# First expert stage of a two-layer block: every expert on every token, changed to tokens' rows sent by expert into padded tiles

## The diff under test

The first expert stage gets the form of the second. The routed features leave `experts`, which keeps the three shared chunks. GpSimd sends each token's row four times (once for each chosen expert, two copies of the rows with numbers in the last column), with 64 indirect DMAs, into 80 padded tiles; the slots are blanked first. Each tile is then loaded, turned, multiplied in plain float32 by its expert's matrices (the 176 hidden features as two halves of 88), and its outputs are sent to their tokens. At the end all four outputs of a token are loaded, weighted and added to x. `ffn1` is unchanged but for two groups of semaphores that are now made by the program and passed to both stages.

```diff
+                    if sent:
+                        dve.tensor_scalar(chosen[:, :, :], rank[:, :, :], TOPK0 - 0.5, None, ALU.is_lt).then_inc(chosen_ready, 1)
                     dve.scalar_tensor_tensor(s[:, :, :], rank[:, :, :], TOPK0 - 0.5, s[:, :, :], ALU.is_lt, ALU.mult).then_inc(weights_ready, 1)
+                    dve.wait_ge(weights_ready, 1)
                 else:
                     dve.wait_ge(prob_ready, 1)
...
-CHUNKS0 = [(P, True)] * (F0 // P) + [(P, False), (P, False), (SHID0 - 2 * P, False)]
-
-
-def ffn0(nc, x_sb, xnT, ident, comb_dram, w):
-    n_all = F0 + SHID0
...
-        wt = Weights(sc, CHUNKS0, 2, False, False)
-        wt.piece_loads = 2
...
-        routing(nc, "route0", xnT, ident, w["Wg"].rearrange("(h p) e -> p h e", p=P), comb_dram, True, load)
-        experts(nc, "ffn0", x_sb, xnT, comb_dram, HID0, ACT.Silu, wt, load_piece)
...
+CHUNKS0 = [(P, False), (P, False), (SHID0 - 2 * P, False)]
+
+TILES0 = TOK * TOPK0 // P + E
+SLOTS0 = TILES0 * P
...
+def ffn0(nc, x_sb, xr, xnT, ident, rows_dram, outs_dram, w, rows_stored, yo_stored):
+    with scope(nc, "r0") as rc:
+        w13 = rc.sb("w13", [P, CH, E, 2 * HID0])
+        w2 = rc.sb("w2", [HH0, 2, E, D])
+        blank = rc.sb("blank", [P, 8, D + 1])
+        sent = Sent(rc, TOPK0, TILES0)
+        routed_loaded = rc.sem("routed_loaded")
+        blank_set = rc.sem("blank_set")
+        rows_blank = rc.sem("rows_blank")
+        numbered = rc.sem("numbered")
+        copied = rc.sem("copied")
+        with scope(nc, "w0") as sc:
+            wt = Weights(sc, CHUNKS0, 2, True, False, 2)
+            wt.piece_loads = 3
+            def load(sp):
+                for p in range(2):
+                    f0, f1 = F0 + p * 2 * P, min(F0 + (p + 1) * 2 * P, F0 + SHID0)
+                    for dst, src in ((wt.raw1[p], w["W1"]), (wt.raw3[p], w["W3"])):
+                        sp.dma_start(dst[:, :, 0:f1 - f0], src[:, f0:f1].rearrange("(h p) f -> p h f", p=P)).then_inc(wt.arrived[p], 16)
+                    if p == 0:
+                        sp.dma_start(wt.raw2[p][:, :, :], w["W2"][f0:f1, :].rearrange("(k p) c -> p k c", p=P)).then_inc(wt.arrived[p], 16)
+                    else:
+                        sp.dma_start(wt.raw2[p][0:f1 - f0, 0, :], w["W2"][f0:f1, :]).then_inc(wt.arrived[p], 16)
+                sp.wait_ge(blank_set, 2)
+                for j in range(SLOTS0 // (8 * P)):
+                    sp.dma_start(rows_dram[j * 8 * P:(j + 1) * 8 * P, :].rearrange("(p r) c -> p r c", p=P), blank[:, :, :]).then_inc(rows_blank, 16)
+                for j, src in enumerate((w["W1"], w["W3"])):
+                    for h in range(CH):
+                        sp.dma_start(w13[:, h, :, j * HID0:(j + 1) * HID0],
+                                     src[h * P:(h + 1) * P, 0:F0].rearrange("p (e f) -> p e f", e=E)).then_inc(routed_loaded, 16)
+                for i in range(2):
+                    sp.dma_start(w2[:, i, :, :], w["W2"][0:F0, :].rearrange("(e i q) c -> q i e c", e=E, i=2)[:, i, :, :]).then_inc(routed_loaded, 16)
+            def number(pool, k):
+                return pool.iota(xr.bitcast(I32)[:, :, k % 2, D], [[P * TOPK0, NT]], base=k, channel_multiplier=TOPK0)
+            def set_up(pool):
+                pool.memset(blank[:, :, :], 0.0).then_inc(blank_set, 1)
+                for k in range(2):
+                    number(pool, k).then_inc(numbered, 1)
+                pool.wait_ge(blank_set, 1)
+                pool.memset(blank.bitcast(I32)[:, :, D], NOWHERE).then_inc(blank_set, 1)
+            def parts(act):
+                act.activation(xr[:, :, 1, 0:D], xr[:, :, 0, 0:D], ACT.Copy).then_inc(copied, 1)
+            def send(pool):
+                pool.wait_ge(rows_blank, 16 * (SLOTS0 // (8 * P)))
+                pool.wait_ge(sent.slot_ready, 1)
+                pool.wait_ge(copied, 1)
+                for k in range(TOPK0):
+                    if k >= 2:
+                        pool.wait_ge(rows_stored[k % 2], 16 * NT)
+                        number(pool, k).then_inc(numbered, 1)
+                    pool.wait_ge(numbered, max(k + 1, 2))
+                    for t in range(NT):
+                        pool.indirect_dma_start(rows_dram, bass.IndirectOffsetOnAxis(ap=sent.slot[:, k, t:t + 1], axis=0), xr[:, t, k % 2, :], None,
+                                                bounds_check=SLOTS0 - 1, oob_is_err=False).then_inc(rows_stored[k % 2], 16)
+            sent.set_up, sent.parts = set_up, parts
+            routing(nc, "route0", xnT, ident, w["Wg"].rearrange("(h p) e -> p h e", p=P), None, True, load, sent=sent)
+            experts(nc, "ffn0", x_sb, xnT, None, P, ACT.Silu, wt, None, send=send)
+        with scope(nc, "q0") as sc:
+            NX, NY, NB = 8, 4, 4
...
+            N = TILES0
+            with nc.Block() as block:
+                @block.sync
+                def _(sp):
+                    def load_rows(n):
+                        if n >= NX:
+                            sp.wait_ge(x_turned, n - NX + 1)
+                            m = n - NX
+                            sp.wait_ge(yo_stored[m % NY], 16 * (m // NY + 1))
+                        sp.dma_start(xg[n % NX][:, :], rows_dram[n * P:(n + 1) * P, :]).then_inc(xg_loaded[n % NX], 16)
+                    for i in range(2):
+                        sp.wait_ge(rows_stored[i], 16 * NT * TOPK0 // 2)
+                    for n in range(N):
+                        load_rows(n)
+                    for i in range(NY):
+                        sp.wait_ge(yo_stored[i], 16 * (N // NY))
+                    for t in range(NT):
+                        if t >= NB:
+                            sp.wait_ge(added, (t - NB + 1) * TOPK0)
+                        sp.dma_start(back[t % NB][:, :, :], outs_dram[t * P:(t + 1) * P, :].rearrange("p (k c) -> p k c", k=TOPK0)).then_inc(back_loaded[t % NB], 16)
+                @block.gpsimd
+                def _(pool):
+                    back_to = outs_dram.rearrange("t (k c) -> (t k) c", k=TOPK0)
+                    for n in range(N):
+                        pool.wait_ge(xg_loaded[n % NX], 16 * (n // NX + 1))
+                        pool.wait_ge(yo_out, n + 1)
+                        pool.indirect_dma_start(back_to, bass.IndirectOffsetOnAxis(ap=xg[n % NX].bitcast(U32)[:, D:D + 1], axis=0), yo[n % NY][:, :], None,
+                                                bounds_check=TOK * TOPK0 - 1, oob_is_err=False).then_inc(yo_stored[n % NY], 16)
+                @block.tensor
+                def _(pe):
+                    def turn(n):
+                        pe.wait_ge(xg_loaded[n % NX], 16 * (n // NX + 1))
+                        if n >= 2:
+                            pe.wait_ge(xT_out, n - 1)
+                        for c in range(CH):
+                            mm = pe.transpose(px[n % 2][:, c * P:(c + 1) * P], xg[n % NX][:, c * P:(c + 1) * P], ident[:, :])
+                        mm.then_inc(x_turned, 1)
+                    def up(n, e):
+                        pe.wait_ge(xT_out, n + 1)
+                        if n >= 2:
+                            pe.wait_ge(hid_done, n - 1)
+                        for c in range(CH):
+                            mm = pe.matmul(pu[n % 2][:, 0:2 * HID0], xT[n % 2][:, c, :], w13[:, c, bass.ds(e, 1), :].rearrange("p o f -> p (o f)"),
+                                           start=(c == 0), stop=(c == CH - 1))
+                        mm.then_inc(up_ready, 1)
+                    def turn_hidden(n):
+                        pe.wait_ge(hid_done, n + 1)
+                        if n >= 2:
+                            pe.wait_ge(hT_out, n - 1)
+                        for i in range(2):
+                            mm = pe.transpose(ph[n % 2][0:HH0, i * P:(i + 1) * P], hid[n % 2][:, i * HH0:(i + 1) * HH0], ident[:, :])
+                        mm.then_inc(h_turned, 1)
+                    def down(n, e):
+                        pe.wait_ge(hT_out, n + 1)
+                        if n >= 2:
+                            pe.wait_ge(yo_out, n - 1)
+                        for i in range(2):
+                            mm = pe.matmul(py[n % 2][:, 0:D], hT[n % 2][:, i, :], w2[:, i, bass.ds(e, 1), :].rearrange("p o c -> p (o c)"),
+                                           start=(i == 0), stop=(i == 1))
+                        mm.then_inc(y_ready, 1)
+                    pe.wait_ge(routed_loaded, 16 * 6)
+                    turn(0)
+                    owners = {}
+                    for n in range(N + 2):
+                        if n < N:
+                            owners[n] = pe.value_load(sent.owner[0:1, n:n + 1], min_val=0, max_val=E - 1)
+                        if n + 1 < N:
+                            turn(n + 1)
+                        if n < N:
+                            up(n, owners[n])
+                        if 1 <= n <= N:
+                            turn_hidden(n - 1)
+                        if n >= 2:
```

(111 more changed lines are left out.)

## The program it belongs to

```python
DIM, INTER, E, TOPK, G, TOPK_G, N_SHARED = 256, 176, 16, 4, 4, 2, 2   # SHARED_INTER = 352
scores = softmax(xt @ Wg.T)                        # xt: layer norm of x, (2048, 256)
group_scores = scores.reshape(T, G, E // G).max(axis=-1)
gmask = ...                                        # the best TOPK_G groups of each token
topi = top_k(where(gmask, scores, -inf), TOPK)[1]
weights = take_along_axis(scores, topi, axis=1)
combine = zeros((T, E)).at[arange(T)[:, None], topi].add(weights)
h = silu(einsum('td,eid->eti', xt, W1)) * einsum('td,eid->eti', xt, W3)
y = einsum('etd,te->td', einsum('eti,edi->etd', h, W2), combine)
z = silu(xt @ Ws1.T) * (xt @ Ws3.T) @ Ws2.T        # shared experts, all tokens
x = x + y + z
```

## Where the time went without the edit

| what | value |
|---|---|
| median time | 2862.22 us |
| profiled execution's own time | 2858.97 us |
| its span, first to last instruction | 2857.1 us |
| TensorE busy (matmuls) | 2394.1 us, 84% |
| VectorE busy | 1632.4 us, 57% |
| ScalarE busy | 1057.4 us, 37% |
| GpSimd busy | 770.0 us, 27% |
| mean granted TensorE clock | 0.893 |
| read from and written to memory | 107.17 MB, 20.16 MB |

### One profiled run, no edit

One profiled execution on the slowest core, in us unless ns is written; L12 is line 12 of the kernel. 1 busy time (PEld: TensorE's weight loads), 2 busy tenths in 40 slices (PEclk: granted clock), 3 DMA queues, 4 the chain that ended last, 5 costly groups with the idle time before them and its releaser, 6 DMA issues. The chain is left out here.

```text
span 2857.1 us, 71741 instructions
## 1 busy us (share of the span) xinstructions
PE 2394.1 (84%) x28837; PEld 1988.4 (70%) x28837; DVE 1632.4 (57%) x3293; ACT 1057.4 (37%) x2279; POOL 770.0 (27%) x742
## 2 busy tenths in 40 slices
PE   3999999999999976757755999996899998854795
PEld 2788888888888863444444888885799997543664
DVE  4666767766777656545637644444455556345623
ACT  1555566655565643303311222221344443211132
POOL 1222222222222214001102443442333332311432
PEclk7999999999999997657767999998899999856897
DMA  4100000000000000000013211111222221004234
GB/s 139 31 16 20 19 19 16 19 17 22 17 19 19 16 2 24 3 4 3 2 39 104 88 56 52 55 55 40 69 67 62 67 63 35 18 4 153 96 99 139
DMA packets 89494, 127.71 MB, mean 45 GB/s; under 512 B 14266, under 2 KB 53604, under 8 KB 88164
## 3 DMA queue, kind: packets, MB, share of 16 engines
q1 hardware_dynamic: 84788, 115.85, 14.3%
q0 software_dynamic: 3840, 8.42, 0.8%
q10 hardware_dynamic: 704, 1.05, 0.2%
HBM read 107.17 MB, written 20.16 MB: 45 GB/s over the span
## 5 line engine op out<-in xcount | busy, mean ns | idle before, releaser
L395 POOL TENSOR_TENSOR xm_cxl<-xm_cx,xm_cxh 128x512 fp32r<-128x512 f32 x64 | 81.7, 1277 | 655.1 <-ACT xm_cxh L567 655.1
L429 PE MATMUL xm_KA<-xa_wkvh,xm_cxh 128*128 128x512 f32 x512 | 212.2, 414 | 17.3 <-POOL xm_cxl L395 16.3
L628 ACT ACTIVATE xm_pr<-xm_sm,xm_neg 128x257 f32<-128x257 f32 x256 | 128.9, 505 | 216.9 <-DVE xm_neg L725 216.9
L429 PE MATMUL xm_KA<-xa_wkvh,xm_cxl 128*128 128x512 f32 x512 | 203.1, 397 | 0.0
L429 PE MATMUL xm_KA<-xa_wkvl,xm_cxh 128*128 128x512 f32 x512 | 202.8, 396 | 0.0
L1845 DVE TENSOR_TENSOR ffn_gate<-ffn_p,ffn_gate 128x512 f32<-128x512 f32 (+1 forms) x100 | 69.1, 691 | 205.5 <-POOL ffn_gate L1759 180.6
L1780 ACT ACTIVATE ffn_gate<-ffn_p 128x512 f32<-128x512 f32 (+1 forms) x100 | 60.0, 600 | 334.3 <-PE ffn_p L1705 334.3
L1759 POOL TENSOR_TENSOR ffn_gate<-ffn_gate,ffn_cb 128x512 f32<-128x512 f32 x88 | 115.2, 1309 | 251.6 <-ACT ffn_gate L1780 251.6
L2374 POOL TENSOR_TENSOR lm_cxl<-lm_cx,lm_cxh 128x512 fp32r<-128x512 f32 x64 | 82.6, 1291 | 254.9 <-DVE lm_cxh L2592 254.9
L764 DVE TENSOR_TENSOR xm_oT<-xm_S,xa_bv 128x512 f32<-128x512 f32 x64 | 44.3, 692 | 152.7 <-PE xm_S L539 152.7
L1705 PE MATMUL ffn_acc<-ffn_w2h,ffn_hh 128*128 128x256 f32 (+1 forms) x432 | 122.6, 284 | 6.7 <-DVE ffn_hl L1852 6.7
(11 more groups left out here) (447 smaller groups left out, 6943.0 us busy)
## 6 DMA issues: line engine op xcount, KB each, us to landing
xm_cx<-in_ctxT SPq DMA_DIRECT2D x64, 256.0 KB, 2.7
lm_cx<-in_ctxT SPq DMA_DIRECT2D x64, 256.0 KB, 3.2
lm_v<-dram_la_v_last SPq DMA_DIRECT2D x64, 136.0 KB, 3.4
ffn_cb<-dram_f_comb SPq DMA_DIRECT2D x32, 256.0 KB
dram_f_rows<-r_blank SPq DMA_DIRECT2D x6, 1028.0 KB, 8.9
q_xg<-dram_f_rows SPq DMA_DIRECT2D x48, 128.5 KB, 2.2
w_raw<-in_f_W SPq DMA_DIRECT2D x24, 256.0 KB, 3.2
q_back<-dram_f_outs SPq DMA_DIRECT2D x16, 256.0 KB, 4.0
```

The lines of the kernel that those rows point to most:

```text
L395: pool.tensor_tensor(cxl[k][:, :, :], cx[k][:, :, :], cxh[k].bitcast(F32)[:, :, :], ALU.subtract).then_inc(cx_cut, 1)
L429: mm = pe.matmul(out, a, b, start=(i == 0), stop=(i == len(flat) - 1))
L628: act.activation(pr[:, j, :], sm[:, j, :], ACT.Exp, bias=neg[:, j:j + 1], accum_out=tot[:, j:j + 1]).then_inc(exp_out, 1)
```

## Timing with the edit

Change in run time: -3.1%.

The kernel with the change takes 2769.98 us (median of four runs, 2769.47 to 2773.1) against 2862.19 us before: ratio 0.969, 95% interval 0.9678 to 0.9702, so 92 us less. It is faster, as forecast, but by more than twice the forecast 39 us and outside the range.

What follows compares the result with a forecast made beforehand. The prediction took TensorE to bound the kernel where the change acts. From the end of the ranking, its terms summed to 406 us against 445 before, a gain of some 39 us: 2823 us, range 2796 to 2854.

Steps and rivals of the forecast that it cites:

- TensorE bounds both forms: First expert stage: TensorE busy 98.98 of 100 us before; the new tile loop, shaped like the second stage's, also bound by TensorE.
- the sends set when the tiles begin: Ahead of the tiles: 64 sends need 85 us, 88 with renumbering; twelve shared chunks (about 52 us) run beneath them.
- the price of a tile: New tile loop of the first expert stage: 2.97 us a tile, 237 us for 80, from the second stage's 2.13 us.
- bias product that goes: Tile step carried over from the second expert stage: its bias product disappears, -0.16 us a tile.
- up products, 256 to 352 columns: Tile step: two up products widened from 256 to 352 columns, 1.06 to about 1.45 us.
- second down product: Tile step: the down product is done twice, +0.53 us a tile.
- second hidden turning: Tile step: the turning of the hidden features is done twice, +0.12 us a tile.
- The gathering: Behind the tiles: 64 additions of 0.485 us with waits on 8.4 MB, about 40 us.
- slot numbers: After the end of the ranking, in the changed kernel's sum: 16 us for slot numbers.
- 5 for loads: In the changed kernel's sum: 5 us for zeroing the rows and loading weights at one time.
- first rows and a cold clock: In the changed kernel's sum, listed between sends and tiles: 11 us for first rows and a cold clock.
- a loop bound by hand-overs at 3.6 us a tile: Tile loop bound by hand-overs between engines, not TensorE: adds 50 us, ends near 2873 us; chance of slower overall 0.08.

## Review

### Why the forecast was right in direction and missed the size

**The main cause of the gain** is that the work of TensorE, which binds the stage, shrinks: 88 chunks that multiply every token with every expert give way to 80 tiles of sent rows. Every chunk lay wholly on the path: with the 88 routed chunks alone left out of the kernel before, it took 2490.3 us instead of 2859.28 beside it, and the stage ended 367.5 us earlier. The change puts 277 us in their place (the stage ends at 1881.0 instead of 1603.9 us): 367.5 - 277 = 90 us, of which the trace shows 88.5 at the end of the kernel. What was removed is measured by one run, but its trace and its time agree (367.5 and 369 us). The dense stage paid 4.18 us for 512 tokens x 128 features, 0.064 ns for each pair of token and feature, of which there are 2048 x 2816 = 5.8 million; the tiles pay 2.49 us for 128 slots x 176 features, 0.111 ns a pair, but for 80 x 128 x 176 = 1.8 million. A pair is dearer in the tiles, the turnings (0.44 us a tile) included, but there are 3.2 times fewer.

**Right: TensorE bounds both forms, and the chunks' whole time is removed.** TensorE is busy 98.98 of 100 us in the dense stage and 182.00 of 182.00 us in the steady tiles. Leaving out one turning and one down product shortens a tile from 2.49 to 1.95 us, by just the 0.54 us that lie between their starts in the trace. The Trainium skill, in "Perfetto Trace Analysis", section "Tensor Engine Instruction (MATMUL, LD_WEIGHTS)", says that the profiler reckons a matmul's end rather than observing it. The trace fits that, though passes that overlap would show the same: one of 256 columns is shown 379 ns long, and the next starts 0.22 us after it. So prices are read from starts, and a busy share alone does not show that TensorE binds; the shortened tile does.

**Right: the sends set when the tiles begin.** Forecast were 88 us for the 64 indirect DMAs that send the rows; they took 86.8 us, and the twelve chunks of the shared experts beneath them ended 23 us before them. With half of the sends the kernel took 2741.96 us, and the first tile's load came 27 us sooner, right behind the shared chunks.

**The step that failed: the price of a tile, 2.97 us, 237 us for 80.** It measured 2.49 us; from the first up product to the end of the last it is 197 us, 40 of the 49 us by which the added parts were reckoned too dear (404 us forecast from the end of the ranking to the end of the gathering, 355 measured). The forecast carried the second stage's step of 2.13 us over and exchanged its terms, and the terms were mispriced:

| term | forecast, us | measured, us | by what |
|---|---|---|---|
| bias product that goes | -0.16 | -0.50 | the second stage's step is 1.63 us without it |
| up products, 256 to 352 columns | +0.39 | +0.31 | 1.18 against 0.87 us, in proportion to the columns |
| second down product | +0.53 | +0.43 | left out of the tile |
| second hidden turning | +0.12 | +0.11 | left out of the tile |

The bias product is the largest: 0.34 us a tile, 27 us over 80 tiles. The forecast gave no row for its 0.16 us, and the trace of the kernel before showed 0.31 us for the product's own step. Leaving it out of the second stage also took 0.09 us off the turning before it and 0.10 off the up products after it. The chain of waits books these 0.19 us to the up products, which the forecast therefore read as 1.06 us, where without that neighbour they take 0.87; the rule that they go by their columns held. The 0.53 and 0.12 us of the second half had no row either; the same chain has 0.43 and 0.11. With the chain's own steps for the three (0.31, 0.43 and 0.11) the sum would have been 2.75 us a tile, 220 us: about half of the miss could be read before, and the rest is what the bias product costs its neighbours, carried over with the columns (0.19 x 352 / 256 = 0.26 us). The forecast's own terms add up to 3.01 us, where it has 2.97.

**Smaller misses.** The gathering took 35 us instead of 40, bound by its additions: with half of its bytes loaded they took as long. The 16 us for slot numbers and 5 for loads became 18.9 us from the end of the ranking to the first send. From the last send to the first up product it took 9.9 us, where 11 were put for first rows and a cold clock; the up products of tile 0, at clock 0.50, took 2.36 instead of 1.18 us, which is within the tiles' 197. The last output took 7.3 us instead of 7, and the stages behind this one 1.9 us more than before, as reckoned.

**The forecast's rival, a loop bound by hand-overs at 3.6 us a tile,** did not come: between 1656 and 1838 us TensorE's products waited for no other engine, and a shorter product made the tile shorter by its own step.

### What to carry to other kernels

When a loop's step is carried over to another loop, price each instruction from the start of one to the start of the next, not from durations, which overlap; look for a row for every term; and price what disappears together with what it does to its neighbours. A change from dense to sent experts can be reckoned from the products on each side: here 3.2 times fewer at 1.7 times the price, with sends and gathering on top (277 us in all, of which the tiles are 197). Look also for what ends last around the loop: here sends beneath shared work, and a gathering bound by additions and not by bytes.

### What was not expected of the hardware

A bias product of two rows by 256 columns held 0.50 us of a tile's step in the fast float32 format and 0.81 us in plain float32, while two plain passes of 256 columns with 128 rows take 0.43 us. In plain float32 its weight load and that of the product behind it start only with their own matmuls, after 0.17 and 0.33 us of idle time; without the bias product the load starts 0.10 us ahead. The Trainium skill, in "TensorE: Matmul & The Clock Gate", section "Why this matters for your kernels", says that a single matmul of 32 rows takes the time of one of 128. Products of 88 rows agree (0.87 us for four passes of 256 columns, as for four of 128 rows); this product of two rows does not: it held more than one of 128 rows in the same loop takes. Few rows alone are not shown to be the cause. Ahead of the second expert stage's sends, plain products of 18 rows by 256 columns follow one another, and 24 passes of them took 10.6 us at clock 0.50 (1.2 GHz), 0.44 us each; the up products of tile 0 at that clock took 0.59 us for a pass of 352 columns, which is 0.43 for 256. What stays open is two rows against the place between products of 128 rows.
